# Attention with relative positions on one core: keys laid out far blocks first, and relative terms of the second group over 384 columns

## The chip, the cores and the metric

The kernel runs on one core of a Trainium2 chip. Its time is the device time of one execution in microseconds; the median of three runs is compared. A core has TensorE (matmuls, written PE in the profile; PEld are its weight loads), VectorE (DVE), ScalarE (ACT), GpSimd (POOL) and SyncE (SP, which issues the DMAs here). Each engine runs its own queue of instructions in order, and they wait for one another on semaphores.

## What is computed

Sixteen batches of 512 tokens with 128 features go through one transformer layer: layer norm, attention with 16 heads of 8 features and relative positions, a residual, layer norm, and a mixture of 8 experts (two per token) with 2 shared ones. The change touches the attention:

```python
rel_pos = jnp.arange(L)[None, :] - jnp.arange(L)[:, None] + (MAX_LEN - 1)    # MAX_LEN = 128
rel_k = relative_k[rel_pos]            # 255 rows; a negative index counts from the end, one too large is the last row
rel_v = relative_v[rel_pos]
scores = jnp.einsum('bhld,bhrd->bhlr', Q, K) * scale
scores = scores + jnp.einsum('bhld,lrd->bhlr', Q, rel_k)
attn = jax.nn.softmax(scores, axis=-1)
out = jnp.einsum('bhlr,bhrd->bhld', attn, V)
out = out + jnp.einsum('bhlr,lrd->bhld', attn, rel_v)
```

For a key that lies 127 or more positions behind its query in the sequence's order (a larger index), the relative row is always the last one. So the relative term of such a key doesn't depend on the distance, and it can be put into the key itself: the key plus the last relative row. The 512 keys of a batch are four blocks of 128. For queries of block g, all blocks from g + 2 on are **far** in this sense; the others are **near**.

## The kernel before

**Tiling.** Attention runs over 8 pairs of batches (`pair_steps`): pair 0, then a loop of three turns with two pairs each, then pair 7. A pair has 16 steps of 32 query rows (8 quads of 4 rows, with all 16 heads of both batches), so steps 0 to 3 belong to query block 0 (group 0), steps 4 to 7 to group 1, and so on (`group = s // GROUP_STEPS`). A step has two rounds, j = 0 and 1, of 4 quads each. The scores of a quad fill one bank of PSUM: 128 partitions (two batches, two halves of the heads, 32 each) by 512 keys.

**A round on TensorE** (`score_round`) runs in the order in which it is written. First `scores`: the low terms of all four quads (L1205), then for each two quads the first terms (L1187) and the relative terms (L1194). Each is a set of four matmuls, one for each 32 columns of the array. `relative_terms` adds, for a quad, the relative part over the near keys; its last matmul signals `score_done`. Then come products of earlier steps: in round 0 the relative products of step s - 2 (L1277), in round 1 the value products of step s - 1 (L1265) and the transpose of a relative output (L1285). At the end stand 16 transposes of probabilities (L1248), in round 0 those of the step before, in round 1 those of this step's first quads. Ahead of the last transpose TensorE waits for all that the next round's scores need: the exponentials of this round, since the next scores overwrite the same banks, and the evacuations (`next_scores_wait`).

**The other engines in a round.** VectorE waits for `score_done` of quad 0, takes the maxima in three instructions (L789: quad 0, quad 1, quads 2 and 3), then copies two transposed quads (L795) and masks and reduces products (L802, L804, L811, L819, L827). ScalarE takes the exponentials of the four quads (L579), each with a read of its sum, and copies two quads (L568). POOL spreads the queries of a coming step once the scores of a whole step are done: L439, L449 and L455, in this order. Between these, VectorE prepares the next pair: statistics (L726) in steps 4 and 5, variances (L733, L736) in step 6, the normalisation (L742, x_pair) in the two rounds of step 7. SyncE loads a window of relative values (L307) for each step.

**Keys and groups.** `keys` holds for each batch 768 columns: the four plain blocks 0 to 3, then blocks 2 and 3 once more with the last relative row added (`bk_far_col`). `high_keys` and `low_keys` (L537, L538, L749, L750) write them, DMAs of whole rows copy them (L336, L337). Group 0 reads blocks 0 and 1 plain and 2 and 3 far: two runs of 256 columns. Groups 1, 2 and 3 read the 512 plain columns. So the relative terms (L1194) cover 256 columns in group 0 and 512 in the others, block 3 of group 1 among them, though it is far. `values` writes the values in the same two forms, `v_s` and `v_far`, and `value_products` takes `v_far` for the far blocks in group 1 as well.

## Time and profile before

| what | value |
|---|---|
| median of 3 runs | 2237.12 us (2234.93 to 2237.24) |
| the profiled execution | 2237.36 us, its span 2235.6 us |
| granted TensorE clock, mean | 0.991 |
| TensorE matmuls busy | 2122.8 us, 95% |
| VectorE busy | 1701.9 us, 76% |
| ScalarE busy | 1527.9 us, 68% |
| GpSimd busy | 1059.3 us, 47% |
| L1194, relative terms, 512 columns | 3072 matmuls, 233.0 us busy |
| L1194, relative terms, 256 columns | 1024 matmuls, 52.3 us busy |

Attention takes the first 1694 us or so of the span, the feed-forward part the rest. In the timelines a row merges neighbours of one kind: its start, the time from its start to its end, and the count. The end of a matmul is modelled, and four matmuls run side by side, so the time that a set of them takes is read from its start to the next set's start. An fp32 matmul of L1265 and L1277 is recorded as two. The rows below are of the second pair, whose step 0 starts at 249.60 us, step 3 at 286.62, step 4 at 297.98 and step 7 at 333.67.

### The profile page before, as it was taken

The page shows a single profiled execution, that of the slowest core. Times are in us where ns is not written, and L with a number is a line of the kernel's source. Part 1 is how long each engine was busy: PE and PEld are TensorE (multiplying, and loading weights), DVE is VectorE, ACT ScalarE, POOL GpSimd, SP SyncE. Part 2 cuts the span into 40 slices and gives each one's busy share as a digit, 9 for nine tenths or more (in the row PEclk, how much of TensorE's full clock was granted, in tenths as well). Part 3 has the DMA queues.
Part 4 walks back from the last instruction along what each step waited for, and adds up shares of the span by engine and source line. Part 5 has one row for each costly group of instructions (what it writes and reads, how often), then busy time and mean ns, then how long its engine had stood idle before and what let it go on. Part 6 is the DMA issues. An engine that isn't in the chain of part 4 may idle for free.

```text
span 2235.6 us, 90813 instructions
## 1 busy us (share of the span) xinstructions
PE 2122.8 (95%) x37442; PEld 1549.0 (69%) x37442; DVE 1701.9 (76%) x3703; ACT 1527.9 (68%) x3290; POOL 1059.3 (47%) x992
## 2 busy tenths in 40 slices
PE   3999999999989999999899999999998999999998
PEld 1676766776667667676676676767776777777776
DVE  4788788888778888878688888788775676766675
ACT  3666666666666666666566666666664888888887
POOL 2443343344334433443343344434432777776776
PEclk8999999999999999999999999999998999999999
DMA  4112211321221122112212311222111222122110
GB/s 134 42 43 64 71 53 44 83 61 53 64 62 53 50 66 71 51 45 75 61 44 59 84 43 52 64 61 62 43 52 35 28 23 28 19 27 25 26 22 11
DMA packets 255701, 114.70 MB, mean 51 GB/s; under 512 B 142218, under 2 KB 251156, under 8 KB 255348
## 3 DMA queue, kind: packets, MB, share of 16 engines
q1 hardware_dynamic: 255348, 109.60, 20.2%
q8 instruction: 270, 4.42, 0.8%
q14 instruction: 83, 0.68, 0.1%
HBM read 83.34 MB, written 8.39 MB: 41 GB/s over the span
## 4 chain that ended last, share of the span: by engine, by line
PE 67%; DVE 12%; ACT 7%; issue 7%; POOL 3%; SPq 1%; DMA 0%; DVEq 0%; ACTq 0%; POOLq 0%
PE ps L1248 14%; PE ps L1187 9%; PE ps L1265 9%; PE ps L1194 7%; PE ps L1205 6%; PE ps L1277 5%; DVE neg_max L789 5%; POOL probs_t L500 3%; ACT probs L579 3%; ACT probs L646 2%; DVE probs_t L795 2%; PE ps L1431 2%; PE ps L1414 2%; PE ps L1416 2%; PE ps L1415 2%
## 5 line engine op out<-in xcount | busy, mean ns | idle before, releaser
L579 ACT ACTIVATE probs<-ps,neg_max 128x512 f32<-128x512 f32 x1024 | 695.0, 684 | 475.1 <-DVE neg_max L789 475.1
L789 DVE TENSOR_REDUCE neg_max<-ps 128x1 f32<-128x512 f32 (+1 forms) x768 | 619.5, 862 | 170.5 <-PE ps L1194 170.0
L439 POOL TENSOR_TENSOR stat_hi<-q_twice,mask8h 128x1024 f16<-128x1024 f16 x128 | 243.2, 1900 | 896.7 <-PE ps L1194 787.6
L1248 PE MATMUL ps<-const,probs 128*128 128x128 f32 x4096 | 516.3, 275 | 35.6 <-ACT probs L579 17.1
L1248 PEld LDWEIGHTS ps<-const,probs 128*128 128x128 f32 x4096 | 455.4, 142 | 89.1 <-issue 46.8
L795 DVE COPY probs_t<-ps 128x512 f32<-128x512 f32 x512 | 339.9, 685 | 88.7 <-PE ps L1248 84.5
L500 POOL TENSOR_TENSOR probs_t<-probs,probs_t 128x1024 f16<-128x1024 f32 x160 | 340.0, 2133 | 111.2 <-ACT probs_t L652 111.2
L568 ACT ACTIVATE probs_t<-ps 128x512 f32<-128x512 f32 x512 | 288.1, 596 | 98.2 <-PE ps L1248 94.7
L1187 PE MATMUL ps<-keys,stat_hi 128*32 128x512 f16 x4096 | 316.3, 384 | 1.8 <-issue 1.8
L1194 PE MATMUL ps<-rk_split,stat_rel 96*32 96x512 f16 (+1 forms) x4096 | 285.2, 353 | 0.0
L999 DVE SCALAR_TENSOR_TENSOR keys<-ps,comb,keys 128x128 f32<-128x128 f32 x640 | 179.8, 344 | 129.6 <-PE ps L1433 129.6
L455 POOL TENSOR_TENSOR stat_rel<-q_rel,mask4h 96x1024 f16<-96x1024 f16 x128 | 250.6, 1958 | 31.6 <-DVE q_rel L774 31.6
L646 ACT ACTIVATE probs<-ps,b_s 128x512 f32<-128x512 f32 x320 | 205.4, 683 | 53.9 <-PE ps L1416 50.6
L1431 PE MATMUL ps<-w_h,probs_t 128*128 128x128 f16 x1280 | 222.8, 219 | 5.3 <-DVE keys L999 1.8
L1432 PE MATMUL ps<-w_l,probs_t 128*128 128x128 f16 x1280 | 222.6, 219 | 0.0
L1433 PE MATMUL ps<-w_h,probs_t 128*128 128x128 f16 x1280 | 222.6, 219 | 0.0
L1265 PE MATMUL ps<-probs_t,v_s 128*32 128x128 f32 x6656 | 215.5, 272 | 0.0
L1277 PE MATMUL ps<-probs_t,rv_step 128*32 128x128 f32 x6656 | 207.0, 274 | 0.0
L1277 PEld LDWEIGHTS ps<-probs_t,rv_step 128*32 128x32 f32 x6656 | 186.1, 110 | 21.1 <-issue 0.2
L579 ACT ACTIVATION_READ_ACCUMULATOR probs<-ps,neg_max 128x1 f32 x1024 | 200.6, 196 | 0.0
L1265 PEld LDWEIGHTS ps<-probs_t,v_s 128*32 128x32 f32 x6656 | 185.0, 110 | 20.3 <-issue 0.2
L1187 PEld LDWEIGHTS ps<-keys,stat_hi 128*32 128x32 f16 x4096 | 85.6, 95 | 154.6 <-issue 111.2
(136 smaller groups left out, 2870.2 us busy)
## 6 DMA issues: line engine op xcount, KB each, us to landing
rv_step<-in_rv_win SPq DMA_DIRECT2D x128, 512.0 KB, 3.9
keys<-keys SPq DMA_DIRECT2D x64, 96.0 KB, 2.2
x_pair<-in_x SPq DMA_DIRECT2D x8, 512.0 KB, 4.3
q_twice<-q_hi SPq DMA_DIRECT2D x32, 128.0 KB, 2.4
q_lo_pair<-q_lo SPq DMA_DIRECT2D x32, 128.0 KB, 2.8
rel_scratch<-rel_t SPq DMA_DIRECT2D x256, 16.0 KB, 3.2
x_pair<-in_x SPq DMA_DIRECT2D x16, 256.0 KB, 3.2
x_pair<-rel_scratch SPq DMA_DIRECT2D x64, 64.0 KB, 3.9
```

What stands on the lines that cost most here:

```text
L455: nc.gpsimd.tensor_tensor(stat_rel[s % 2][:].rearrange("k q g l h -> k (q g) l h"), quads.unsqueeze(2).broadcast_to([REL_K, QUADS * 4, QT, ...
L500: nc.gpsimd.tensor_tensor(hid_l[:, n % SLOTS, :, :], hid[:, n % 2, :, :], hid_h[:, n % SLOTS, :, :], ALU.subtract).then_inc(hid_low, 1)
L568: nc.scalar.activation(probs_t[s % 2][:, q, :, :].rearrange("p r c -> p (r c)"), ps[:, tr_bank(q, piece), :], ACT.Copy).then_inc(evac_act, 1)
L579: nc.scalar.activation(probs[:, q, :], ps[:, i, :], ACT.Exp, bias=neg_max[:, q:q + 1], accum_out=row_sum[parity][:, s * QUADS + q:s * QUAD ...
L789: nc.vector.tensor_reduce(neg_max[:, IN_ROUND * j + at:IN_ROUND * j + at + n], ps[:, at:at + n, :], op=ALU.max, axis=AX_X, negate=True).th ...
L795: nc.vector.tensor_copy(probs_t[s % 2][:, q, :, :].rearrange("p r c -> p (r c)"), ps[:, tr_bank(q, piece), :]).then_inc(evac_dve, 1)
L1187: nc.tensor.matmul(columns(ps[at:at + 32, q % IN_ROUND, :], group), stat_hi[s % 2][:, half, b, q, :], near_keys(k_both[parity][:, half, b, ...
L1194: last = nc.tensor.matmul(ps[32 * g:32 * g + 32, q % IN_ROUND, 0:near], stat_rel[s % 2][:, q, g, :, :].rearrange("k l h -> k (l h)"), rk_s ...
L1248: last = nc.tensor.transpose(ps[:, bank, rt * P:(rt + 1) * P], probs[:, q, rt * P:(rt + 1) * P], ident)
L1265: nc.tensor.matmul(ps[32 * g:32 * g + 32, AV_BANK, b * P:(b + 1) * P], values[:, 32 * g:32 * g + 32], cols, start=rt == 0, stop=rt == RT - ...
L1277: last = nc.tensor.matmul(ps[32 * g:32 * g + 32, AV_BANK, (2 + half) * P:(3 + half) * P], rv_step[:, RT - 1 - rt, q * 32:q * 32 + 32], pro ...
L1431: nc.tensor.matmul(y, hid_h[:, place, k, rows], w2_h[:, e, k, :], start=k == 0, stop=False)
```

## The change

The 768 key columns are laid out as the two far blocks and then the four plain ones: 2 far, 3 far, 0, 1, 2, 3. Then any four neighbouring blocks are what some group needs: group 0 reads from column 0 (2 far, 3 far, 0, 1), group 1 from column 128 (3 far, 0, 1, 2), groups 2 and 3 from column 256 (0 to 3). The columns of scores and of probabilities follow this order, far blocks first, and the products with values and with relative values address their blocks accordingly. Group 1 now uses block 3 in its far form, and its relative terms cover the last 384 columns instead of all 512.

```diff
@@ -57,7 +57,6 @@
 FAR = 2
 FAR_COLS = (RT - FAR) * P
 KEYS = L + FAR_COLS
-NEAR_GROUP = RT - FAR
 START = 1
 
 
@@ -534,8 +533,8 @@
 
                 act.wait_ge(k_ready, START + pair * 2 + b + 1)
                 plain = q_f[:, b * L:(b + 1) * L]
-                nc.scalar.activation(k_hi[parity][:, b, 0:L], plain, ACT.Identity, bias=bks_col[:, 0:1])
-                nc.scalar.activation(k_hi[parity][:, b, L:KEYS], plain[:, FAR * P:L], ACT.Identity, bias=bk_far_col[:, 0:1]).then_inc(hi_ready, 1)
+                nc.scalar.activation(k_hi[parity][:, b, FAR_COLS:KEYS], plain, ACT.Identity, bias=bks_col[:, 0:1])
+                nc.scalar.activation(k_hi[parity][:, b, 0:FAR_COLS], plain[:, FAR * P:L], ACT.Identity, bias=bk_far_col[:, 0:1]).then_inc(hi_ready, 1)
 
             def natural_queries(pair, b, bank):
 
@@ -746,8 +745,8 @@
 
                 dve.wait_ge(hi_ready, START + pair * 4 + b + 1)
                 plain = q_f[:, b * L:(b + 1) * L]
-                nc.vector.scalar_tensor_tensor(k_lo[:, b, 0:L], plain, bks_col[:, 0:1], k_hi[parity][:, b, 0:L], ALU.add, ALU.subtract)
-                nc.vector.scalar_tensor_tensor(k_lo[:, b, L:KEYS], plain[:, FAR * P:L], bk_far_col[:, 0:1], k_hi[parity][:, b, L:KEYS],
+                nc.vector.scalar_tensor_tensor(k_lo[:, b, FAR_COLS:KEYS], plain, bks_col[:, 0:1], k_hi[parity][:, b, FAR_COLS:KEYS], ALU.add, ALU.subtract)
+                nc.vector.scalar_tensor_tensor(k_lo[:, b, 0:FAR_COLS], plain[:, FAR * P:L], bk_far_col[:, 0:1], k_hi[parity][:, b, 0:FAR_COLS],
                                                ALU.add, ALU.subtract).then_inc(operands_ready, 1)
 
             def low_queries(pair, b):
@@ -1173,25 +1172,28 @@
                 last.then_inc(proj_done, 1)
 
 
-            def near_keys(rows, group):
-                return rows.rearrange("k (a c) -> k a c", c=FAR * P)[:, 0::2, :] if group == 0 else rows[:, 0:L]
-
-            def columns(rows, group):
-                return rows.rearrange("p (a c) -> p a c", c=FAR * P) if group == 0 else rows
+
+            def group_keys(rows, group):
+                start = min(group, RT - FAR) * P
+                return rows[:, start:start + L]
+
+            def group_blocks(group):
+                far = [(block, True) for block in range(min(RT, group + FAR), RT)]
+                return far + [(block, False) for block in range(RT - len(far))]
 
             def first_terms(parity, s, q):
                 group = s // GROUP_STEPS
                 for b in range(2):
                     for half in range(2):
                         at = b * 64 + half * 32
-                        nc.tensor.matmul(columns(ps[at:at + 32, q % IN_ROUND, :], group), stat_hi[s % 2][:, half, b, q, :],
-                                         near_keys(k_both[parity][:, half, b, :], group), start=False, stop=False, skip_group_check=True)
+                        nc.tensor.matmul(ps[at:at + 32, q % IN_ROUND, :], stat_hi[s % 2][:, half, b, q, :],
+                                         group_keys(k_both[parity][:, half, b, :], group), start=False, stop=False, skip_group_check=True)
 
             def relative_terms(s, q):
-                near = FAR * P if s // GROUP_STEPS == 0 else L
+                near = min(RT, s // GROUP_STEPS + FAR) * P
                 window = L - QT - ROWS * s - QT * q
                 for g in range(4):
-                    last = nc.tensor.matmul(ps[32 * g:32 * g + 32, q % IN_ROUND, 0:near], stat_rel[s % 2][:, q, g, :, :].rearrange("k l h -> k (l h)"),
+                    last = nc.tensor.matmul(ps[32 * g:32 * g + 32, q % IN_ROUND, L - near:L], stat_rel[s % 2][:, q, g, :, :].rearrange("k l h -> k (l h)"),
                                             rk_split[:, window:window + near], start=False, stop=True, skip_group_check=True)
                 last.then_inc(score_done, 1)
 
@@ -1202,8 +1204,8 @@
                     for b in range(2):
                         for half in range(2):
                             at, row = b * 64 + half * 32, 64 * (half ^ (q % 2))
-                            nc.tensor.matmul(columns(ps[at:at + 32, q % IN_ROUND, :], group), stat_lo[s % 2][row:row + 64, b, q, :],
-                                             near_keys(source[row:row + 64, b, :], group), start=True, stop=False, skip_group_check=True)
+                            nc.tensor.matmul(ps[at:at + 32, q % IN_ROUND, :], stat_lo[s % 2][row:row + 64, b, q, :],
+                                             group_keys(source[row:row + 64, b, :], group), start=True, stop=False, skip_group_check=True)
 
             def scores(parity, s, j):
                 duos = (2 * j, 2 * j + 1)
@@ -1257,11 +1259,11 @@
                     pe.wait_ge(rel_reduced, START + pair * STEPS + s)
                 if s == 0:
                     pe.wait_ge(operands_ready, START + pair * 6 + 5 + b)
-                for rt in range(RT):
+                for rt, (block, far) in enumerate(group_blocks(group)):
                     for g in range(4):
                         at = b * 64 + (g // 2) * 32
                         cols = probs_t[s % 2][:, :, rt, at:at + 32].rearrange("p q (l h) -> p q l h", l=QT)[:, :, :, (g % 2) * 4:(g % 2) * 4 + 4]
-                        values = v_s[:, b * 4 + rt, :] if rt < group + FAR else v_far[:, b, rt - FAR, :]
+                        values = v_far[:, b, block - FAR, :] if far else v_s[:, b * 4 + block, :]
                         nc.tensor.matmul(ps[32 * g:32 * g + 32, AV_BANK, b * P:(b + 1) * P], values[:, 32 * g:32 * g + 32], cols,
                                          start=rt == 0, stop=rt == RT - 1, skip_group_check=True)
 
@@ -1271,11 +1273,11 @@
 
                     pe.wait_ge(rel_t_ready, START + pair * STEPS + s)
                     pe.wait_ge(rv_landed, START + (pair * STEPS + s + 1) * 16)
-                for rt in range(near):
+                for block in range(near):
                     for g in range(4):
                         q = half * 4 + g
-                        last = nc.tensor.matmul(ps[32 * g:32 * g + 32, AV_BANK, (2 + half) * P:(3 + half) * P], rv_step[:, RT - 1 - rt, q * 32:q * 32 + 32],
-                                                probs_t[s % 2][:, q, rt, :], start=rt == 0, stop=rt == near - 1, skip_group_check=True)
+                        last = nc.tensor.matmul(ps[32 * g:32 * g + 32, AV_BANK, (2 + half) * P:(3 + half) * P], rv_step[:, RT - 1 - block, q * 32:q * 32 + 32],
+                                                probs_t[s % 2][:, q, RT - near + block, :], start=block == 0, stop=block == near - 1, skip_group_check=True)
                 if half == 1:
                     last.then_inc(av_done, 1)
 
```

The change doesn't move instructions of ScalarE, VectorE, POOL or SyncE; on TensorE the widths of group 1's relative terms change, and the far values come ahead of the others. In the rows below, `ps` is PSUM, `keys` with `stat_lo` or `stat_hi` are low and first terms, `rk_split` with `stat_rel` the relative terms, `rv_step` the window of relative values, `probs` the probabilities, `probs_t` their transposes. Lines of the new kernel are one less or two more than those of the old.

TensorE in step 4's first round, before:

```order
L1205 MATMUL ps<-keys,stat_lo 32x512 x16
L1187 MATMUL ps<-keys,stat_hi 32x512 x8
L1194 MATMUL ps<-rk_split,stat_rel 32x512 x8
L1187 MATMUL ps<-keys,stat_hi 32x512 x8
L1194 MATMUL ps<-rk_split,stat_rel 32x512 x8
L1277 MATMUL ps<-probs_t,rv_step 32x128 x16
L1248 MATMUL ps<-const,probs 128x128 x16
```

and now:

```order
L1207 MATMUL ps<-keys,stat_lo 32x512 x16
L1189 MATMUL ps<-keys,stat_hi 32x512 x8
L1196 MATMUL ps<-rk_split,stat_rel 32x384 x8
L1189 MATMUL ps<-keys,stat_hi 32x512 x8
L1196 MATMUL ps<-rk_split,stat_rel 32x384 x8
L1279 MATMUL ps<-probs_t,rv_step 32x128 x16
L1250 MATMUL ps<-const,probs 128x128 x16
```

Two rows have 384 columns where they had 512; all else stands as it stood.

TensorE in step 4's second round, before:

```order
L1205 MATMUL ps<-keys,stat_lo 32x512 x16
L1187 MATMUL ps<-keys,stat_hi 32x512 x8
L1194 MATMUL ps<-rk_split,stat_rel 32x512 x8
L1187 MATMUL ps<-keys,stat_hi 32x512 x8
L1194 MATMUL ps<-rk_split,stat_rel 32x512 x8
L1265 MATMUL ps<-probs_t,v_s 32x128 x8
L1265 MATMUL ps<-probs_t,v_far 32x128 x8
L1265 MATMUL ps<-probs_t,v_s 32x128 x8
L1265 MATMUL ps<-probs_t,v_far 32x128 x8
L1285 MATMUL ps<-const,rel_o 128x128
L1248 MATMUL ps<-const,probs 128x128 x16
```

and now:

```order
L1207 MATMUL ps<-keys,stat_lo 32x512 x16
L1189 MATMUL ps<-keys,stat_hi 32x512 x8
L1196 MATMUL ps<-rk_split,stat_rel 32x384 x8
L1189 MATMUL ps<-keys,stat_hi 32x512 x8
L1196 MATMUL ps<-rk_split,stat_rel 32x384 x8
L1267 MATMUL ps<-probs_t,v_far 32x128 x8
L1267 MATMUL ps<-probs_t,v_s 32x128 x8
L1267 MATMUL ps<-probs_t,v_far 32x128 x8
L1267 MATMUL ps<-probs_t,v_s 32x128 x8
L1287 MATMUL ps<-const,rel_o 128x128
L1250 MATMUL ps<-const,probs 128x128 x16
```

Here, too, the relative terms are narrower, and in the value products of step 3 the far blocks change places with the near ones. The numbers of instructions are the same.

## Rows read from the trace of the kernel before

**Rows 1.** The page: engine, busy us (share of the span), instructions.

```profile
PE 2122.8 (95%) x37442; PEld 1549.0 (69%) x37442; DVE 1701.9 (76%) x3703; ACT 1527.9 (68%) x3290; POOL 1059.3 (47%) x992
```

**Rows 2.** Stretches of steps 3 and 4 of the second pair; first column is the length.

```profile
core 0: us, PE busy (x) PEld busy (x) DVE busy (x) ACT busy (x) POOL busy (x), PEclk, DMA share, GB/s
286.62:297.98 11.36, 10.73 (x226) 8.04 (x226) 9.13 (x17) 7.96 (x21) 5.24 (x7) 1.00 0.19 52
297.98:309.88 11.90, 11.55 (x228) 8.07 (x227) 9.28 (x18) 7.96 (x21) 5.25 (x7) 1.00 0.18 50
```

**Rows 3.** Timeline of TensorE, step 3: start us, us, line, tiles, count [idle before].

```profile
286.62 0.63 PE L1205 MATMUL ps<-keys,stat_lo 64*32 64x512 f16 x16
...
287.62 0.39 PE L1194 MATMUL ps<-rk_split,stat_rel 96*32 96x256 f16 x8
287.84 0.61 PE L1187 MATMUL ps<-keys,stat_hi 128*32 128x512 f16 x8
288.27 0.39 PE L1194 MATMUL ps<-rk_split,stat_rel 96*32 96x256 f16 x8
...
292.00 0.33 PE L1248 MATMUL ps<-const,probs 128*128 128x128 f32 x1 [0.63 <-ACT probs L579]
292.25 0.63 PE L1205 MATMUL ps<-keys,stat_lo 64*32 64x512 f16 x16
```

**Rows 4.** Timeline of TensorE, step 4, up to the start of step 5.

```profile
297.98 0.63 PE L1205 MATMUL ps<-keys,stat_lo 64*32 64x512 f16 x16
...
298.98 0.61 PE L1194 MATMUL ps<-rk_split,stat_rel 96*32 96x512 f16 x8
299.41 0.61 PE L1187 MATMUL ps<-keys,stat_hi 128*32 128x512 f16 x8
299.85 0.61 PE L1194 MATMUL ps<-rk_split,stat_rel 96*32 96x512 f16 x8
...
303.46 0.33 PE L1248 MATMUL ps<-const,probs 128*128 128x128 f32 x1 [0.35 <-ACT probs L579]
303.72 0.63 PE L1205 MATMUL ps<-keys,stat_lo 64*32 64x512 f16 x16
...
309.88 0.63 PE L1205 MATMUL ps<-keys,stat_lo 64*32 64x512 f16 x16
```

**Rows 5.** Timelines of VectorE (steps 3 and 4) and ScalarE (step 4).

```profile
287.95 2.42 DVE L789 TENSOR_REDUCE neg_max<-ps 128x1 f32<-128x512 f32 x3 [1.25 <-PE ps L1194]
...
299.42 2.42 DVE L789 TENSOR_REDUCE neg_max<-ps 128x1 f32<-128x512 f32 x3 [1.35 <-PE ps L1194]
...
303.12 0.20 ACT L579 ACTIVATION_READ_ACCUMULATOR probs<-ps,neg_max 128x1 f32 x1
...
308.86 0.20 ACT L579 ACTIVATION_READ_ACCUMULATOR probs<-ps,neg_max 128x1 f32 x1
```

**Rows 6.** Timelines of ScalarE, TensorE, VectorE and POOL, steps 6 and 7.

```profile
333.04 0.20 ACT L579 ACTIVATION_READ_ACCUMULATOR probs<-ps,neg_max 128x1 f32 x1
...
333.67 0.63 PE L1205 MATMUL ps<-keys,stat_lo 64*32 64x512 f16 x16
...
338.07 0.69 DVE L795 COPY probs_t<-ps 128x512 f32<-128x512 f32 x1 [0.55 <-PE ps L1248]
...
340.46 1.11 DVE L742 TENSOR_SCALAR x_pair<-x_pair,mv,rstd 128x128 f32<-128x128 f32 x4
341.48 2.42 DVE L789 TENSOR_REDUCE neg_max<-ps 128x1 f32<-128x512 f32 x3
...
345.58 2.48 DVE L742 TENSOR_SCALAR x_pair<-x_pair,mv,rstd 128x128 f32<-128x128 f32 x4
...
341.97 1.89 POOL L439 TENSOR_TENSOR stat_hi<-q_twice,mask8h 128x1024 f16<-128x1024 f16 x1 [5.64 <-PE ps L1194]
...
345.25 1.96 POOL L455 TENSOR_TENSOR stat_rel<-q_rel,mask4h 96x1024 f16<-96x1024 f16 x1
```

**Rows 7.** Timeline of TensorE where the loop over pairs turns.

```profile
663.52 0.63 PE L1205 MATMUL ps<-keys,stat_lo 64*32 64x512 f16 x16 [3.24 <-issue]
```

## The prediction

> **What bounds the kernel now.** I read the page's busy shares first, then the engines' timelines over one pair of batches with a table of stretches. TensorE is busy 95% of the span and VectorE 76% [rows 1], so TensorE is the candidate; but a share over the whole span does not say which wait ends a given round, and the change touches only four of the sixteen steps of a pair. So those steps have to be read one by one. The timeline has a gift for this: step 3 (group 0) and step 4 (group 1) of the same pair run the same list of instructions, except that the relative terms (L1194) have 256 columns in step 3 and 512 in step 4. The step is 11.36 us long with 256 and 11.90 us with 512 [rows 2], at the full granted clock in both. The change puts 384 there, half way.
>
> A step has two rounds, which end differently.
>
> First round (j = 0). It starts at 286.62 and ends at 292.25 in step 3 (5.63 us), and at 297.98 and 303.72 in step 4 (5.74 us). In both the last transpose stands waiting for ScalarE's exponentials: 0.63 us in step 3 and 0.35 us in step 4 [rows 3, 4]. So this round is a chain: first score, VectorE's maxima, exponentials, last transpose. TensorE has slack in it. Only what delays the *first* score of the round counts: VectorE's maxima begin 1.33 us after the round's start in step 3 and 1.44 us after it in step 4 [rows 3 to 5].
>
> Second round (j = 1). 292.25 to 297.98 is 5.73 us in step 3, 303.72 to 309.88 is 6.16 us in step 4 [rows 3, 4]. No wait of TensorE shows in either. In step 4's first round, where the exponentials decide, the last of them is read out at 303.12 + 0.20 = 303.32 and the round ends 0.40 us later; in its second round it is read out at 308.86 + 0.20 = 309.06 and the round ends 0.82 us later [rows 4, 5]. So TensorE's own work bounds the second round, with 0.42 us of slack in the chain beside it.
>
> **The change, part by part.**
>
> *384 columns in place of 512.* Eight matmuls of L1194 with 512 columns take 0.43 us from their start to that of the next group (298.98 to 299.41), and with 256 columns 0.22 us (287.62 to 287.84) [rows 3, 4]. Four of them run at a time in four column groups, so eight are two waves; the two values are proportional to the columns, with next to no fixed part. No row has 384 columns; the bounds are 0.22 us and 0.43 us, and since time goes with columns between them I take the middle, 0.32 us: 0.107 us less for each eight. There are 32 matmuls per step (two rounds of two groups of eight), 4 steps, 8 pairs: 1024 matmuls, 128 groups of eight, or 13.7 us of TensorE's time in all. That is the ceiling of the gain.
>
> *What of it reaches the end of a round.* In the second round, all of it: 2 x 0.107 = 0.21 us, and the difference between steps 3 and 4 confirms it (6.16 - 5.73 = 0.43 us for 256 columns, half is 0.215). The slack covers it: the chain itself starts 0.05 us earlier, and the rest takes 0.16 of the 0.42 us. In the first round only what brings the first score forward: four of the eight matmuls, 0.05 us; and again half of 5.74 - 5.63 = 0.11 us is 0.055. The other 0.16 us turns into a longer wait of the last transpose (0.35 becomes about 0.5 us). So a step gains 0.055 + 0.215 = 0.27 us, not 0.43.
>
> *Steps 6 and 7.* In these VectorE does work for the next pair between its copies and the next maxima, so the chain has to be followed there. Steps 4 and 5 give 0.54 us, step 6's first round 0.055. In step 6's second round the last exponential is read out at 333.04 + 0.20 = 333.24 and the round ends at 333.67 [rows 6]: 0.43 us, so the slack is 0.03 only, and the maxima behind VectorE's variances decide with it. VectorE's stretch ahead of them hangs on TensorE's transposes, which come 0.21 us sooner, so the round still gains; 0.035 us of it is lost to the used-up slack, and step 7 starts 0.775 us sooner. Its first round adds 0.055. In its second round the maxima start late, at 341.48, behind the normalisation of L742; but that stretch of VectorE, too, begins with a wait for transposes, at 338.07 [rows 6], and these come 0.21 us sooner. The second half of L742 (345.58, 2.48 us, where the first took 1.11) ends only after POOL's L455 of 345.25, which is third behind L439 at 341.97; that is released by step 7's scores, and these come 0.21 us sooner as well. Together 0.775 + 0.055 + 0.21 = 1.04 us where step 8's first maxima start, in place of 4 x 0.27 = 1.08. The last pair has nothing to prepare and gets 1.08. Total: 7 x 1.04 + 1.08 = 8.4 us.
>
> *After group 1.* Everything later in the pair waits on these engines and not on a clock of its own, so the shift stays: steps 8 to 15 and the feed-forward part run the same instructions with the same waits, earlier. A window of relative values is fetched every step and no wait for it shows among the waits of steps 4 to 7.
>
> *Keys in the other layout.* The writes of the high and low keys (ScalarE, VectorE) keep their shapes, 512 and 256 columns, and only change places; the copies by DMA move whole rows of the same length. Cost zero by construction. In group 0 the scores read one run of 512 columns instead of two of 256. Eight matmuls of L1187 in group 0 take 0.43 us (287.84 to 288.27) where they read two runs, and 0.44 us in group 1 (299.41 to 299.85) where they read one [rows 3, 4]. So the pattern costs nothing now and nothing is gained. It is hidden by nothing either; it simply isn't there.
>
> *Order of value products.* The far blocks come first. The same 32 matmuls of the same shape run behind the same waits, which all stand ahead of the first of them. Zero.
>
> *Sum.* Profiled execution 2237.36 us (span 2235.6) less 8.4 is 2229.0. The median of the runs shown is 2237.12, 0.24 lower, which gives 2228.7; I take 2229.0, 0.37% less. A difference of 0.2% (4.5 us) is about what a measurement of this kernel can tell from no change.
>
> **The rivals.**
>
> *A: the whole 13.7 us arrives.* It would if the first rounds were also bound by TensorE. Against it: the waits of 0.35 and 0.63 us for the exponentials. For it: in steps 6 and 7 the relative products are half as many again, and the wait shrinks below what the profile reports. Time: 2237.4 - 13.7 = 2223.7.
>
> *B: steps 6 and 7 give nothing in their second rounds,* because VectorE's preparations end last there in a way that the change does not shorten. Gain: 8 pairs x (2 x 0.27 + 2 x 0.055) = 5.2 us, so 2232.2. Against it: both chains start from work of TensorE [rows 6].
>
> *C: the shorter matmul is not shorter,* or the change does not narrow them on the chip: 2237.4. Against it: the order of instructions shows 384 columns, and 256 columns do run in half the time of 512.
>
> *D, slower: VectorE and POOL change places in step 7.* L742's second half took 2.48 instead of 1.11 us beside POOL's L455: one of the two holds the other off. The first half ends at 340.46 + 1.11 = 341.57, and POOL's L439 starts at 341.97 [rows 6], 0.40 us behind. If the scores that release L439 came more than 0.4 us sooner against VectorE, L742 would be held for L439's 1.89 us in each of 7 pairs: 13.2 - 8.4 = 4.8 us slower, 2242. But VectorE's chain moves by about 0.99 us there and POOL's by 1.04, so the distance shrinks by 0.05 only. What the rows show agrees with a rule of the Trainium skill (page "SBUF — State Buffer", section "Who interferes with whom"): VectorE and GpSimd share one port pair, as an exclusive lock, and whoever issues first keeps the other out for its whole instruction. By that rule the outcome hangs on order alone, so a small shift costs either nothing or a whole instruction; the time would be the 2242 of this rival if the order turned.
>
> **How the numbers follow.** Forecast 84%, A 5%, B 5%, C 4%, D 2%. The ends of the forecast's own range: the price of 384 columns lies between those of 256 and 512 and could be off by a fifth (1.7 us), and the timed runs spread over 2.3 us (2234.93 to 2237.24); TensorE also stands 3.24 us for want of instructions where the loop over pairs turns [rows 7], and this varies (it can move the total by some 2 us). Together 2225.5 to 2232, which reaches half way to A and just to B. Faster by over 0.2%: forecast, A and half of B, 92%. Within 0.2%: the other half of B and C, 6%. Slower: 2%.
>
> **What would show it.** In the profile after: 1024 matmuls of 384 columns, eight of them in 0.32 to 0.33 us; steps 4 and 5 of a pair 11.63 us long, with first rounds of 5.68 to 5.69 and second rounds of 5.94 to 5.95; the wait of the last transpose in step 4's first round near 0.5 us; steps of groups 0, 2 and 3 unchanged to 0.02 us; TensorE's busy time some 13 us lower in all while the span falls by 8.4. First rounds of 5.53 would speak for A, second rounds of 6.16 in steps 6 or 7 for B, a first half of L742 longer than 2 us for D. What would make the prediction wrong is a second chain that I took for slack: the exponentials in the second rounds, if they need more than the 0.4 us that I gave them.

## The result, and the profile after

| | median | runs | ratio to the kernel before, 95% interval |
|---|---|---|---|
| before | 2237.12 us | 2234.69 to 2238.9 (7) | |
| changed | 2228.44 us | 2226.56 to 2232.16 (7) | 0.9967, 0.9956 to 0.9979 |

The changed kernel is 0.33% faster, 8.7 us by the medians and 7.4 us by the ratio. The forecast was 2229.0 us, 8.4 us less than the profiled execution of before. The profile after has a span of 2226.6 us and these busy shares:

```profile
PE 2111.8 (95%) x37442; PEld 1549.4 (70%) x37442; DVE 1699.9 (76%) x3703; ACT 1526.4 (69%) x3290; POOL 1059.8 (48%) x992
```

The profiled span is 9.0 us shorter and TensorE's busy time 11.0 us ([rows 1]). The matmul groups by shape, line, shape and count, then busy us and mean ns:

```profile
L1196 PE MATMUL ps<-rk_split,stat_rel 96*32 96x512 f16 x2048 | 155.3, 379 | 0.0
L1196 PE MATMUL ps<-rk_split,stat_rel 96*32 96x384 f16 x1024 | 64.0, 325 | 0.0
L1196 PE MATMUL ps<-rk_split,stat_rel 96*32 96x256 f16 x1024 | 53.1, 281 | 0.0
```

A thousand and twenty-four matmuls have 384 columns now. The timeline of TensorE, step 4 of the second pair (L1207 starts a round, L1196 are the relative terms, L1250 the transposes):

```profile
298.89 0.63 PE L1207 MATMUL ps<-keys,stat_lo 64*32 64x512 f16 x16
...
299.89 0.50 PE L1196 MATMUL ps<-rk_split,stat_rel 96*32 96x384 f16 x8
300.22 0.61 PE L1189 MATMUL ps<-keys,stat_hi 128*32 128x512 f16 x8
...
304.32 0.33 PE L1250 MATMUL ps<-const,probs 128*128 128x128 f32 x1 [0.51 <-ACT probs L578]
304.57 0.63 PE L1207 MATMUL ps<-keys,stat_lo 64*32 64x512 f16 x16
...
310.52 0.63 PE L1207 MATMUL ps<-keys,stat_lo 64*32 64x512 f16 x16
```

Against [rows 4]: eight matmuls of 384 columns take 0.33 us (299.89 to 300.22) in place of 0.43; the first round takes 5.68 us in place of 5.74 and its last transpose waits 0.51 us in place of 0.35; the second takes 5.95 us in place of 6.16. The table of stretches says it in one line for step 3, which is as it was, and one for step 4 (in [rows 2] 11.36 and 11.90):

```profile
287.53:298.89 11.36, 10.73 (x226) 8.05 (x226) 9.13 (x17) 7.95 (x21) 5.24 (x7) 1.00 0.18 52
298.89:310.52 11.63, 11.12 (x227) 8.07 (x227) 9.22 (x18) 7.96 (x21) 5.25 (x7) 1.00 0.18 51
```

Steps 6 and 7, where VectorE prepares the next pair, in the timelines of ScalarE, TensorE, VectorE and POOL (compare [rows 6]):

```profile
333.20 0.20 ACT L578 ACTIVATION_READ_ACCUMULATOR probs<-ps,neg_max 128x1 f32 x1
...
327.82 0.63 PE L1207 MATMUL ps<-keys,stat_lo 64*32 64x512 f16 x16
...
333.80 0.63 PE L1207 MATMUL ps<-keys,stat_lo 64*32 64x512 f16 x16
...
340.38 1.10 DVE L741 TENSOR_SCALAR x_pair<-x_pair,mv,rstd 128x128 f32<-128x128 f32 x4
...
345.51 2.42 DVE L741 TENSOR_SCALAR x_pair<-x_pair,mv,rstd 128x128 f32<-128x128 f32 x4
347.85 2.41 DVE L788 TENSOR_REDUCE neg_max<-ps 128x1 f32<-128x512 f32 x3
...
341.84 1.89 POOL L438 TENSOR_TENSOR stat_hi<-q_twice,mask8h 128x1024 f16<-128x1024 f16 x1 [5.34 <-PE ps L1196]
...
345.12 1.95 POOL L454 TENSOR_TENSOR stat_rel<-q_rel,mask4h 96x1024 f16<-96x1024 f16 x1
```

Step 6's second round takes 333.80 - 327.82 = 5.98 us, 0.035 more than in step 4, and its last exponential is read out at 333.40, 0.40 us before the round's end: this is where the 0.03 us of slack ran out. The first half of L741 (L742 before) is as short as it was, 1.10 us; the second half (2.42 us) again ends behind POOL, 0.86 us after the end of L454 (345.12 + 1.95), where it was 0.85 us behind L455 before. The first maxima of step 8 in the kernel before:

```profile
347.98 2.41 DVE L789 TENSOR_REDUCE neg_max<-ps 128x1 f32<-128x512 f32 x3
```

From the start of step 4 to the first maxima of step 8 it was 50.00 us before (297.98 to 347.98) and is 48.96 us now (298.89 to 347.85): 1.04 us, the number of the forecast.

Over all eight pairs (0 to 7) I took the starts of the rounds from the timelines and added up the rounds. "Group 1" stands for steps 4 to 7 of all pairs, to which the first round of each step 8 is added, since the last of the gain arrives in it. In us:

```
                        span    group 1 and    three first    the two turns     from the last
                                8's 1st round  rounds         of the loop       round to the end
before                  2235.6     436.5          21.1           36.7              553.2
changed                 2226.6     428.8          22.7           35.7              551.0
changed, once more      2224.4     428.3          21.2           33.9              553.2
```

Group 1 gives 7.7 us in the first profile and 8.2 in the second. In the first, step 5's second round took 6.27 us instead of 5.95 in pairs 3 and 4, and 5.99 in pair 5 (in the second it took 6.09 in pair 2 and 5.99 in pair 3, and nothing elsewhere). Without these stalls both give 8.4. The other columns move by up to 3 us with no part of the change in them; the last section says what they are. All the other rounds together took 1144.1, 1144.1 and 1143.9 us in the three profiles: outside group 1 nothing moved by more than 0.2 us in all. So of the 9.0 us by which the first profile's span is shorter 7.7 lie in group 1, and the rest is what these columns, and the 0.4 us by which the first round began later, happened to add up to.

### The profile page after: what moved, and what is told of

It reads as the page before. It is cut to its first block, busy times and chain, and to the rows that moved or that the text cites. A ratio compares the mean times of both kernels' runs of the same rounds, so it can differ in the third digit from the quotient of the medians.

```text
span 2226.6 us, 90813 instructions
## 1 busy us (share of the span) xinstructions
PE 2111.8 (95%) x37442; PEld 1549.4 (70%) x37442; DVE 1699.9 (76%) x3703; ACT 1526.4 (69%) x3290; POOL 1059.8 (48%) x992
## 4 chain that ended last, share of the span: by engine, by line
PE 68%; DVE 12%; issue 8%; ACT 7%; POOL 3%; SPq 1%; DMA 0%; DVEq 0%; ACTq 0%; POOLq 0%
PE ps L1250 15%; PE ps L1189 9%; PE ps L1267 9%; PE ps L1196 6%; PE ps L1207 6%; PE ps L1279 5%; DVE neg_max L788 5%; POOL probs_t L499 3%; ACT probs L578 3%; ACT probs L645 2%; DVE probs_t L794 2%; PE ps L1433 2%; PE ps L1416 2%; PE ps L1418 2%; PE ps L1417 2%
## 5 line engine op out<-in xcount | busy, mean ns | idle before, releaser
L438 POOL TENSOR_TENSOR stat_hi<-q_twice,mask8h 128x1024 f16<-128x1024 f16 x128 | 243.6, 1903 | 890.2 <-PE ps L1196 781.1
L1250 PE MATMUL ps<-const,probs 128*128 128x128 f32 x4096 | 518.5, 276 | 38.8 <-ACT probs L578 19.2
L1250 PEld LDWEIGHTS ps<-const,probs 128*128 128x128 f32 x4096 | 456.2, 142 | 94.0 <-issue 51.7
L1196 PE MATMUL ps<-rk_split,stat_rel 96*32 96x512 f16 (+2 forms) x4096 | 272.4, 341 | 0.0
L454 POOL TENSOR_TENSOR stat_rel<-q_rel,mask4h 96x1024 f16<-96x1024 f16 x128 | 250.6, 1958 | 31.8 <-DVE q_rel L773 31.8
L1196 PEld LDWEIGHTS ps<-rk_split,stat_rel 96*32 96x32 f16 x4096 | 110.3, 97 | 113.7 <-issue 2.9
```

The source lines that it names most:

```text
L454: nc.gpsimd.tensor_tensor(stat_rel[s % 2][:].rearrange("k q g l h -> k (q g) l h"), quads.unsqueeze(2).broadcast_to([REL_K, QUADS * 4, QT, ...
L1196: last = nc.tensor.matmul(ps[32 * g:32 * g + 32, q % IN_ROUND, L - near:L], stat_rel[s % 2][:, q, g, :, :].rearrange("k l h -> k (l h)"), ...
L1250: last = nc.tensor.transpose(ps[:, bank, rt * P:(rt + 1) * P], probs[:, q, rt * P:(rt + 1) * P], ident)
```

## The experiments

All runs are compared with the kernel before on the same chip, five rounds each. The first three kernels and the two narrow ones leave out or misplace a part of group 1's relative terms; they are there for their times. "Step 4 to 8" is the time from the start of step 4 to the first maxima of step 8 in the second pair, "all pairs" the same sum as in the table's second column, against 436.5 us before.

```
                        median   ratio to before (95%)      step 4 to 8   all pairs
new layout, 512         2234.65  0.9995 (0.9986 to 1.0004)    50.00        436.5
old layout, 384         2227.79  0.9965 (0.9953 to 0.9977)    48.95        428.3
new layout, 256         2218.99  0.9924 (0.9911 to 0.9938)    47.93        420.0
changed, once more      2226.23  0.9957 (0.9943 to 0.9971)    48.96        428.3
narrow first rounds     2233.79  0.9987 (0.9978 to 0.9996)    49.81        435.0
narrow second rounds    2229.79  0.9965 (0.9952 to 0.9979)    49.33        431.5
early first score       2226.07  0.9951 (0.9936 to 0.9965)    49.08        429.3
early, steps 2 to 5     2225.34  0.9950 (0.9936 to 0.9963)    48.88        427.6
changed, a third time   2228.60  0.9962 (0.9948 to 0.9975)    49.10        428.9
```

**The layout alone.** The changed kernel with the old width.

```diff
-                near = min(RT, s // GROUP_STEPS + FAR) * P
+                near = FAR * P if s // GROUP_STEPS == 0 else L
```

> The new key layout and the new order of value products alone: group 1 still runs its relative terms over all 512 columns, starting at column 0 of the bank (its scores are not the reference's). Theory (the gain is the narrower relative terms, the layout costs nothing): same as the kernel before, 2237 us within 1.5, first rounds of step 4 5.74 us and second rounds 6.16 us. Rival (contiguous reads or the order of the value products bring part of the gain): 2230 to 2235, and steps 2 and 3 shorter than 11.37 us.

Timeline of TensorE, step 4 of the second pair, and VectorE's first maxima of step 8:

```profile
298.71 0.63 PE L1207 MATMUL ps<-keys,stat_lo 64*32 64x512 f16 x16
...
304.45 0.63 PE L1207 MATMUL ps<-keys,stat_lo 64*32 64x512 f16 x16
...
310.61 0.63 PE L1207 MATMUL ps<-keys,stat_lo 64*32 64x512 f16 x16
...
348.71 2.41 DVE L788 TENSOR_REDUCE neg_max<-ps 128x1 f32<-128x512 f32 x3
```

5.74 and 6.16 us, and 50.00 us from step 4 to step 8, as before the change; the rounds outside group 1 take 1144.1 us, as before. The layout, the contiguous reads of group 0 and the order of the value products are worth nothing in either direction. The median is 1.2 us lower than before's on that chip, which is inside the interval (0.9986 to 1.0004).

**The width alone.** The kernel before with 384 columns.

```diff
-                near = FAR * P if s // GROUP_STEPS == 0 else L
+                near = min(RT, s // GROUP_STEPS + FAR) * P
```

> The kernel before with group 1's relative terms cut to 384 columns (columns 0 to 383), nothing else changed; block 3 of group 1 then lacks its relative term, so the scores are not the reference's. Theory: the whole gain of the change, 8.4 us, so about 2228.7; rounds 5.69 and 5.95 us. Rival (the layout matters): less than half of it, over 2233.

Timeline of TensorE, step 4:

```profile
299.15 0.63 PE L1205 MATMUL ps<-keys,stat_lo 64*32 64x512 f16 x16
...
304.83 0.63 PE L1205 MATMUL ps<-keys,stat_lo 64*32 64x512 f16 x16
...
310.77 0.60 PE L1205 MATMUL ps<-keys,stat_lo 64*32 64x512 f16 x9
```

5.68 and 5.94 us: the whole gain, without the layout. But block 3 of group 1 has no relative term in this kernel. The layout is what makes the narrower terms permissible, since block 3's relative row is then in the key; it doesn't pay by itself.

**Narrower still.** 256 columns in group 1.

```diff
-                near = min(RT, s // GROUP_STEPS + FAR) * P
+                near = FAR * P if s // GROUP_STEPS <= 1 else L
```

> The changed kernel with group 1's relative terms cut once more, to 256 columns (the scores lack one block's relative term). Theory: first rounds are a chain behind the first score, second rounds are TensorE's: first rounds 5.63 us, second 5.73 us, steps 6 and 7 give a little less (step 6's second round by 0.08 us); per pair 2.06 us less than before, 7 x 2.06 + 2.16 = 16.6 us, so 2220.5. Rival A (everything TensorE does less arrives): 27.3 us less than before, 2210. Rival (VectorE or ScalarE bound the second rounds at once): no gain over the change, 2228.

Timeline of TensorE, step 4, and VectorE's first maxima of step 8:

```profile
297.30 0.63 PE L1207 MATMUL ps<-keys,stat_lo 64*32 64x512 f16 x16
...
302.93 0.63 PE L1207 MATMUL ps<-keys,stat_lo 64*32 64x512 f16 x16
...
345.23 2.41 DVE L788 TENSOR_REDUCE neg_max<-ps 128x1 f32<-128x512 f32 x3
```

The first round is 5.63 us, as in group 0. Step 4 to 8 takes 47.93 us, 2.07 less than before where 2.06 was worked out, and all pairs give 16.5 us of the 27.3 that TensorE does less. Rival A would have given all of it. So the model of the rounds holds at a second size.

**The changed kernel once more**, no edit.

> The changed kernel as it stands, beside the others on the same chip. Both theories: 8.4 us less than the kernel before, 2228.7. Where the loop over pairs turns, TensorE's stalls vary by some 2 us from run to run; a stall of 0.3 us in step 5's second round of pairs 3 and 4 comes back here if the new code's place in memory makes it, and not if it is chance.

2226.23 us, and group 1's sum is 428.3. The stall of 0.3 us in step 5 is not in pairs 3 and 4 here, and in the third profile of the same kernel one of 0.33 us is in pair 6, with smaller ones (0.05 to 0.15 us) in four other pairs. So it is no property of the code's place. In pair 3 of the first profile it lies inside the last value products (24 of them take 1.15 us where the same row takes 0.83 us otherwise), with no wait shown; what makes it stays open.

**Narrow in the first rounds only, and in the second rounds only.**

```diff
-                near = min(RT, s // GROUP_STEPS + FAR) * P
+                group = s // GROUP_STEPS
+                near = L if group == 1 and q >= IN_ROUND else min(RT, group + FAR) * P
```

(The second kernel has `q < IN_ROUND` there.)

> The changed kernel with 384 columns only in the first rounds (j = 0) of group 1; in the second rounds the relative terms have 512 columns again (scores not the reference's). Theory (first rounds are a chain behind their first score): 0.055 us per first round, and in step 7 the 0.21 us that VectorE's late maxima wait for; 0.22 us per pair, 1.8 us in all, so 2235.3; first rounds 5.69 us, the wait of the last transpose longer by 0.16 us. Rival A (TensorE bounds these rounds too): half of 13.7, 6.8 us, 2230.3.

> The changed kernel with 384 columns only in the second rounds (j = 1) of group 1; 512 in the first ones (scores not the reference's). Theory (TensorE bounds these rounds): 0.215 us each, 0.86 us per pair, 6.9 us in all, so 2230.2; first rounds 5.74, second 5.95 us. Rival B (steps 6 and 7 give nothing): 3.4 us, 2233.7.

Narrow first rounds, timeline of TensorE in step 4, and VectorE's first maxima of step 8:

```profile
300.21 0.63 PE L1208 MATMUL ps<-keys,stat_lo 64*32 64x512 f16 x16
...
305.64 0.33 PE L1251 MATMUL ps<-const,probs 128*128 128x128 f32 x1 [0.51 <-ACT probs L578]
305.90 0.63 PE L1208 MATMUL ps<-keys,stat_lo 64*32 64x512 f16 x16
...
350.02 2.41 DVE L788 TENSOR_REDUCE neg_max<-ps 128x1 f32<-128x512 f32 x3
```

5.69 us with a wait of 0.51 (the second round is 6.16 as before): a first round gives 0.055 us of TensorE's 0.21, and the rest is waiting. The gain over all pairs is 1.5 us (ratio 0.9987, 2.9 us with 0.9 to 4.9 as its interval); 6.8 us, as rival A has it, are outside.

Narrow second rounds, TensorE in steps 4 and 6, VectorE's maxima of step 6's second round and of step 8, and POOL's L438 in step 7:

```profile
298.13 0.63 PE L1208 MATMUL ps<-keys,stat_lo 64*32 64x512 f16 x16
...
303.86 0.63 PE L1208 MATMUL ps<-keys,stat_lo 64*32 64x512 f16 x16
...
309.81 0.63 PE L1208 MATMUL ps<-keys,stat_lo 64*32 64x512 f16 x16
...
327.22 0.63 PE L1208 MATMUL ps<-keys,stat_lo 64*32 64x512 f16 x16
...
333.35 0.63 PE L1208 MATMUL ps<-keys,stat_lo 64*32 64x512 f16 x16
...
329.05 2.42 DVE L788 TENSOR_REDUCE neg_max<-ps 128x1 f32<-128x512 f32 x3
...
347.46 2.40 DVE L788 TENSOR_REDUCE neg_max<-ps 128x1 f32<-128x512 f32 x3
...
341.44 1.89 POOL L438 TENSOR_TENSOR stat_hi<-q_twice,mask8h 128x1024 f16<-128x1024 f16 x1 [5.40 <-PE ps L1197]
```

In step 4: 5.73 and 5.95 us, as expected. In step 6's second round, however, 333.35 - 327.22 = 6.13 us, where I had expected 5.95: the maxima start at 329.05 without a wait for a score, behind VectorE's variances, and with the first rounds wide nothing brings that stretch of VectorE forward. Step 7 is another matter. Its second round is no shorter as TensorE counts it, but POOL's L438 starts 8.09 us after the step's start (333.35 to 341.44) where it was 8.30 us before (333.67 to 341.97), and step 8's first maxima, which stand behind the second half of L741 that POOL holds up, come 14.11 us after it (333.35 to 347.46) in place of 14.31 (333.67 to 347.98). So 0.2 us of the gain arrives there through POOL, from the narrow second rounds alone. Step 4 to 8 gives 0.67 us, not 0.86; what is missing is step 6's. Over all pairs it is 5.0 us instead of the expected 6.9; 0.65 us of the difference are stalls in step 5 as above.

So the two halves are not additive: 0.19 + 0.67 = 0.86 us, but together they give 1.04. The difference is step 6's second round. It takes 6.16 us with narrow first rounds alone, where TensorE's work bounds it, 6.13 with narrow second rounds alone, where VectorE's maxima do, and 5.97 with both: the narrow first round brings VectorE's stretch forward, the narrow second one frees TensorE, and the gain needs both. Half of rival B's mechanism thus exists, in step 6 and not in step 7, and only where the first rounds stay wide.

**The first score earlier.** If a first round is a chain that starts with its first score, half of the low terms can wait:

```diff
+                early = j == 0 and 2 <= s < 2 * GROUP_STEPS
-                for p in duos:
+                for p in duos[0:1] if early else duos:
                     low_terms(parity, s, p)
                 for p in duos:
+                    if early and p == duos[1]:
+                        low_terms(parity, s, p)
```

> The changed kernel with the first rounds of steps 2 to 7 reordered: the low terms of the second two quads (8 matmuls, 0.27 us) come after the first two quads' scores, not ahead of them. The same result as the changed kernel. Theory (the chain from the first score bounds first rounds of groups 0 and 1): the first score is 0.27 us sooner, first rounds of steps 2 to 5 5.36 and 5.41 us in place of 5.63 and 5.68, those of steps 6 and 7 bound by TensorE at about 5.47; 1.3 to 1.5 us per pair, 10 to 12 us in all, so 2217 to 2218. Rival (TensorE bounds them, or the change of tile shape costs as much): 2228 or slower.

Timeline of TensorE, step 4 and step 6, and the maxima of step 4's first round:

```profile
297.07 0.41 PE L1207 MATMUL ps<-keys,stat_lo 64*32 64x512 f16 x8
...
302.46 0.33 PE L1253 MATMUL ps<-const,probs 128*128 128x128 f32 x1 [0.24 <-ACT probs L578]
302.72 0.63 PE L1207 MATMUL ps<-keys,stat_lo 64*32 64x512 f16 x16
...
320.25 0.41 PE L1207 MATMUL ps<-keys,stat_lo 64*32 64x512 f16 x8
...
323.99 1.98 PE L1253 MATMUL ps<-const,probs 128*128 128x128 f32 x16
325.90 0.63 PE L1207 MATMUL ps<-keys,stat_lo 64*32 64x512 f16 x16
...
332.13 0.41 PE L1207 MATMUL ps<-keys,stat_lo 64*32 64x512 f16 x8
...
298.24 2.60 DVE L788 TENSOR_REDUCE neg_max<-ps 128x1 f32<-128x512 f32 x3 [1.09 <-PE ps L1196]
```

In steps 2 and 3 the first rounds fell from 5.63 to 5.44 us, less than the 0.27 us because two sets of eight low terms take longer than one of sixteen (0.34 us to the next line, twice, in place of 0.55). But in step 4 the round is 302.72 - 297.07 = 5.65 us, only 0.03 less than in the changed kernel. The wait is 0.24 us and not 0.51; the maxima of the round, 2.42 us in [rows 5], take 2.60: the third one now waits for the last score, which the late low terms push back. The chain has a second root close behind the first. And step 6's second round grew to 332.13 - 325.90 = 6.23 us, for VectorE's stretch ahead of its maxima hangs on the transposes of the first round. These start 3.74 us after the step's start (320.25 to 323.99), where they start 3.50 us after it in the changed kernel (322.14 to 325.64), because splitting the low terms makes TensorE's own row that much longer, while the second round begins 0.03 us sooner. My 10 to 12 us came down to about 2 against the changed kernel: by the ratios 1.3 to 3.6 us, and the rounds outside group 1 give 3.1 us of which group 1 loses about 1 again.

**Early only in steps 2 to 5.**

```diff
-                early = j == 0 and 2 <= s < 2 * GROUP_STEPS
+                early = j == 0 and 2 <= s < 6
```

> The changed kernel with the late low terms (8 matmuls after the first two quads' scores) only in the first rounds of steps 2 to 5; same result as the changed kernel. In the run with steps 2 to 7 reordered, first rounds went from 5.63 to 5.43 us in steps 2 and 3, from 5.68 to 5.65 in steps 4 and 5 (there the third maximum waited for the last score, so the chain is no longer the first score's), and the second rounds of steps 6 and 7 grew by 0.27 us each. Theory: 0.46 us per pair less than the changed kernel, 3.7 us in all, about 2224 where the changed kernel takes 2227.5. Rival (the growth of the second rounds comes with the reordering itself, wherever it stands): second rounds of steps 2 to 5 longer than 5.73 and 5.95 us, no gain.

> The changed kernel as it stands, on the same chip as the run with steps 2 to 5 reordered, to compare the two. Theory: 8.4 us less than the kernel before, 0.37%; the reordered one 3.7 us less again.

Timeline of TensorE in step 3, and its first maxima:

```profile
287.46 0.41 PE L1207 MATMUL ps<-keys,stat_lo 64*32 64x512 f16 x8
...
292.90 0.63 PE L1207 MATMUL ps<-keys,stat_lo 64*32 64x512 f16 x16
...
298.63 0.41 PE L1207 MATMUL ps<-keys,stat_lo 64*32 64x512 f16 x8
...
288.58 2.44 DVE L788 TENSOR_REDUCE neg_max<-ps 128x1 f32<-128x512 f32 x3 [1.03 <-PE ps L1196]
```

The first maxima begin 1.12 us after the round's start in place of 1.33, and the round takes 5.44 us in place of 5.63; the second round (292.90 to 298.63) stays at 5.73. 2225.34 us against 2228.60 of the changed kernel on the same chip: 3.3 us less by the medians where 3.7 was expected. The intervals of the two (0.9936 to 0.9963, 0.9948 to 0.9975) overlap, so the times alone don't show that this version is the faster one; the rounds do. Without the three places of the last section, all rounds of this profile take 1568.8 us, those of the changed kernel's three profiles 1572.3 to 1573.0, and those with the reordering in steps 2 to 7 1570.3. It is the fastest complete version of these by its rounds, 0.5% ahead of the kernel before; by its times it can't be told from the one with steps 2 to 7 (0.9950 against 0.9951).

## Why the prediction was right, point by point

- *A step gains 0.27 us, 0.055 in the first round and 0.215 in the second.* Measured: 5.74 to 5.68 and 6.16 to 5.95. Shown again by the kernels that narrow only one of them.
- *384 columns take the middle between 256 and 512.* Eight take 0.33 us; forecast 0.32.
- *The rest of TensorE's saving turns into a longer wait of the last transpose, about 0.5 us.* 0.51 us.
- *Steps 6 and 7, 1.04 us in all.* 1.04 us, with the 0.035 us lost in step 6's second round (5.98 us). The way there, that VectorE's and POOL's late work hang on TensorE's transposes and scores, is shown by the kernel with narrow second rounds: in step 6 the gain stays away when the first round's transposes don't move, and in step 7 the 0.2 us arrive because POOL's release by the scores does.
- *The layout and the order of the value products cost nothing.* Shown: 436.5 us over the pairs in both, and 1144.1 us in all other rounds.
- *8.4 us in all.* The pairs give 8.2 us in two of four profiles with 384 columns throughout (the changed kernel once more, and the old layout) and 7.6 to 7.7 in the other two, which have more stalls in step 5's second rounds. Less the stalls it is 8.4 us in all four. The runs of this comparison gave 7.4 us by the ratio, with 4.7 to 9.8 as its interval: that the medians differ by 8.7 us, so close to 8.4, is in part luck, as the places of the last section alone move a run by more than the two differ.
- *Rival D, VectorE and POOL changing places.* It didn't happen: L741's first half is 1.10 us long, and POOL's L438 starts 0.36 us behind its end (340.38 + 1.10 to 341.84), where 0.35 was worked out. By the Trainium skill (page "SBUF — State Buffer", section "Who interferes with whom") whoever issues first has the shared port pair for its whole instruction. The trace agrees in the second half: POOL's L454 was first there (345.12 against 345.51), and L741 ended 0.86 us after it, 0.85 us in the kernel before, though both had moved.

Two statements missed. *TensorE's busy time some 13 us lower*: the line of the relative terms lost 12.9 us (233.0 + 52.3 before, 155.3 + 64.0 + 53.1 now), but the page's total fell by 11.0 only. The transposes' line rose by 2.2 us, from 516.3 to 518.5; a part of this is waiting that counts as busy: the sixteen transposes of step 6's first round (325.64) are recorded as 2.25 us long and were 2.09 before. More goes with the start, where TensorE's clock was lower in this profile (last section): in the changed kernel once more, whose start was as fast as before's, the total fell by 12.9 us, to 2109.9. And *what varies from run to run* was put down to the turn of the loop alone; there are two more places, told in the last section, and the stalls in step 5. That only the *first* score counts in a first round held for this change, but not as a rule: the last score was next in line with a few hundredths to spare once the first one moved, which the reordered kernel showed.

## What to carry to other kernels

Before a saving on the busiest engine is multiplied by its count, take two stretches of the trace that differ in just that size, and read off what each kind of round gives: here 60% of TensorE's saving arrived, because every other round is ended by a chain through VectorE and ScalarE. When such a chain is to be shortened, ask for its second root, and follow the work of the other engines that is released from the place that is moved. Savings in neighbouring rounds can need each other, so test them together as well as apart.

## What had not been expected of the hardware

Much of what separates two runs of one kernel lies in TensorE's clock at three places where the engine has stood still. The first is the start, where it waits 13.66 us for POOL before and 13.26 us in the changed kernel, and then begins its first round at 43.94 and 44.36 us. Stretches of 44 to 70 us, length, busy times and counts, and the third number from the end the granted clock; before:

```profile
44.00:70.00 26.00, 20.26 (x317) 12.71 (x317) 14.73 (x21) 13.68 (x35) 12.64 (x16) 0.88 0.01 2
```

and changed:

```profile
44.00:70.00 26.00, 20.66 (x282) 12.68 (x286) 13.49 (x20) 11.78 (x31) 11.06 (x13) 0.71 0.01 1
```

At a mean of 0.88 of full speed the three first rounds took 21.1 us, at 0.71 they took 22.7, with the same instructions; in other profiles up to 23.4. It isn't a property of the kernel: the changed one had 22.7, 21.2 and 22.8 in its three profiles. The second place is the entry to the feed-forward part, where TensorE stands still for 4.26 us and then runs at the lower of its two levels (1.2 of 2.4 GHz) for a while: from 19.8 to 29.8 us after the start of the last round the mean clock is 0.66 in the changed kernel and 0.54 in the changed kernel once more. TensorE's timeline of the changed kernel where it stands still:

```profile
1696.43 0.66 PE L1384 MATMUL ps<-const,q_f 128*128 128x128 f32 x4 [4.26 <-ACT q_f L629]
```

The next ten microseconds (29.8 to 39.8 us after the start of the last round), in the changed kernel once more:

```profile
1701.07:1711.07 10.00, 7.29 (x51) 4.71 (x50) 2.18 (x6) 5.68 (x8) 6.39 (x3) 0.84 0.56 54
```

and in the first profile of the changed kernel:

```profile
1705.52:1715.52 10.00, 6.88 (x60) 4.44 (x59) 2.51 (x6) 6.62 (x10) 6.38 (x3) 1.00 0.53 52
```

There the low level ended sooner, and the time from the start of the last round to the end was 551.0 us in place of 553.2. The third place is the two turns of the loop, where TensorE waits for instructions, up to 3.3 us at once in the profile of before. Their four rounds took 36.7 us in it, at a mean clock of 0.90 in the first turn and 0.82 in the second, and 33.7 us at 1.00 in both turns in the profile of the early first score, though the longest wait there was 3.3 us as well; the slowest profile had 37.0 us. Added up, the three places took between 607.4 and 611.7 us over the eleven profiles, a difference of 4.3 us, which is half the effect of this change. The sum over the rounds of the pairs repeated within 0.1 us where no stall fell, and told far more than the total.
